# The first units of a fused adjacency-attention and layer-norm kernel, in another order

## The edit

Block 2's norms come from roots, as those of blocks 0 and 1, and half of its sums of squares are ScalarE's, half VectorE's; GpSimd scales block 2 right behind its sums of squares of block 5. Unit 0's cosines make all high passes first, which need `xhi` alone. VectorE makes `xhi` of block 1 in place of ScalarE, does the masks of unit 0 ahead of the sums of squares of blocks 3 and 4, and the Newton steps, the largest norm and the common scale behind the masks of unit 1 or in unit 2. `acc` of blocks 0 and 1 takes the factor `frow` when the first sum of a transposed tile is added, in place of when it is first written. The warm-up of TensorE has 9 matmuls in place of 12, and the first loads stand in another order.

```diff
-    WARM = 12
+    WARM = 9
...
         SCALED = {1: 2, 2: 3, 5: 4, 9: 5, 14: 6, 20: 7}
         FIRST = 2
+        ROOTS = 3
...
             load_x(0)
             load_x(1)
+            load_x(2)
             sp.dma_start(wrow[:, :], wt[:, :]).then_inc(s_w, 16)
             load_xt(0)
             sp.dma_start(bcol[:, :], b.rearrange("(o n) -> o n", o=1).to_broadcast([P, 1])).then_inc(s_b, 16)
-            load_x(2)
+            load_D(units[0])
             load_x(5)
+            load_xt(1)
             load_x(3)
             load_x(6)
-            load_D(units[0])
-            load_xt(1)
             load_x(4)
             load_x(7)
             load_X(units[1])
...
             def scaled(J):
-                if J == FIRST:
+                if J < ROOTS:
+                    pool.wait_ge(s_nrm, 4 * ROOTS)
+                if J == ROOTS:
                     pool.wait_ge(s_newton, 11)
                 pool.wait_ge(s_xT, J - 1)
...
             for J in range(LATER, NB):
                 sums_of_squares(J)
+                if J == LATER:
+                    scaled(FIRST)
             for g in range(UNITS):
-                if g in SCALED:
+                if g in SCALED and SCALED[g] > FIRST:
                     scaled(SCALED[g])
-                if g == 1:
+                if g == 2:
                     sums_unscaled()
...
             def sums_of_squares(J):
                 act.wait_ge(s_x[J], 16)
-                for m in range(C * J, C * J + (2 if J == 0 else C)):
+                for m in range(C * J, C * J + (C if J == 1 else 2)):
...
             sums_of_squares(1)
             act.wait_ge(s_ssqA, 2)
             rooted(block_of(1))
+            sums_of_squares(2)
+            act.wait_ge(s_ssqA, 3)
+            act.wait_ge(s_ssq2, 1)
+            rooted(block_of(2))
             operand(0, accD[:, :])
             table_of(ACT.Tanh, 1)
...
-                    if g == 0 and h == 0:
-                        operand(1, accX[:, :])
...
                 if g == 0:
                     value(0, TZ[:, 0, :])
+                if g == 1:
                     value(1, TZ[:, 1, :])
-                if g == 1:
                     operand(2, TZ[:, 0, :])
                     value(2, TZ[:, 1, :])
...
-            def first_sums_of_squares():
-                dve.wait_ge(s_x[0], 16)
-                for m in range(2, C):
-                    done = nc.vector.tensor_tensor_reduce(squares[:, m, :], xrow[:, m, :], xrow[:, m, :], 1.0, 0.0,
+            def half_sums_of_squares(J, signal):
+                dve.wait_ge(s_x[J], 16)
+                if J:
+                    dve.wait_ge(s_ssq0, 1)
+                for c in range(2, C):
+                    m = C * J + c
+                    done = nc.vector.tensor_tensor_reduce(squares[:, c, :], xrow[:, m, :], xrow[:, m, :], 1.0, 0.0,
                                                           ALU.mult, ALU.add, accum_out=ssq[:, m:m + 1])
-                done.then_inc(s_ssq0, 1)
+                done.then_inc(signal, 1)
+
+            def operand_high(J, psum):
+                dve.wait_ge(s_xT, J + 1)
+                nc.vector.tensor_copy(flat(xhi[:, block_of(J), :]), psum).then_inc(s_hi, 1)
...
             def rest_of_norms():
-                rest = slice(C * FIRST, NC)
+                rest = slice(C * ROOTS, NC)
                 i32 = mybir.dt.int32
-                dve.wait_ge(s_ssqV, C * (LATER - FIRST))
+                dve.wait_ge(s_ssqV, C * (LATER - ROOTS))
...
             nc.vector.memset(epsc[:, :], EPS).then_inc(s_eps, 1)
-            first_sums_of_squares()
-            for J in range(FIRST):
-                dve.wait_ge(s_root, J + 1)
-                norms(block_of(J), 4 * J)
-                scaled(J)
-                if J == 0:
-                    centred_weights()
-                    operand(0, accD[:, :])
-            sums_of_squares(2)
-            sums_of_squares(3)
+            half_sums_of_squares(0, s_ssq0)
+            dve.wait_ge(s_root, 1)
+            norms(block_of(0), 0)
+            scaled(0)
+            half_sums_of_squares(2, s_ssq2)
+            dve.wait_ge(s_root, 2)
+            norms(block_of(1), 4)
+            scaled(1)
+            operand(0, accD[:, :])
+            dve.wait_ge(s_root, 3)
+            norms(block_of(2), 8)
+            centred_weights()
+            operand_high(1, accX[:, :])
             operand(1, accX[:, :])
...
                 part = flat(acc[:, block_of(t.k), :])
                 dve.wait_ge(s_aggX, t.q + 1)
                 dve.wait_ge(s_acc, t.addX)
-                nc.vector.tensor_tensor(part, accX[:, :], part, ALU.add).then_inc(s_acc, 1)
+                if t.k < FIRST and t.a == t.k + 1:
+                    dve.wait_ge(s_rows, 1)
+                    nc.vector.scalar_tensor_tensor(part, part, frow[:, 0:1], accX[:, :], ALU.mult, ALU.add) \
+                        .then_inc(s_acc, 1)
+                else:
+                    nc.vector.tensor_tensor(part, accX[:, :], part, ALU.add).then_inc(s_acc, 1)
...
             def add_D(t):
                 part = flat(acc[:, block_of(t.a), :])
                 dve.wait_ge(s_aggD, t.g + 1)
-                if t.a < FIRST:
-                    if t.a == 0:
-                        dve.wait_ge(s_rows, 1)
-                    nc.vector.tensor_scalar(part, accD[:, :], frow[:, 0:1], None, ALU.mult).then_inc(s_acc, 1)
-                else:
-                    nc.vector.tensor_copy(part, accD[:, :]).then_inc(s_acc, 1)
+                nc.vector.tensor_copy(part, accD[:, :]).then_inc(s_acc, 1)
...
+                    if g == 2 and h == 1:
+                        common_scale()
...
                     if g == 0 and h == 0:
-                        sums_of_squares(4)
+                        sums_of_squares(3)
                 if g == 0:
                     largest_weight()
+                    sums_of_squares(4)
+                if g == 1:
+                    operand(2, TZ[:, 0, :])
+                    add_D(units[0])
                     rest_of_norms()
                     largest_norm()
-                if g == 1:
-                    common_scale()
-                    operand(2, TZ[:, 0, :])
...
+            def first_cosines():
+                right = block_of(0)
+                pe.wait_ge(s_hi, 1)
+                for c in range(C):
+                    nc.tensor.matmul(S[:, c, :], xhi[:, c, :], flat(xhi[:, right, :]), start=True, stop=False)
+                pe.wait_ge(s_lo, 1)
+                for c in range(C):
+                    nc.tensor.matmul(S[:, c, :], xhi[:, c, :], flat(xlo[:, right, :]), start=False, stop=False)
+                    done = nc.tensor.matmul(S[:, c, :], xlo[:, c, :], flat(xhi[:, right, :]), start=False, stop=True)
+                    if c % 2 == 1:
+                        done.then_inc(s_S, 1)
+                    if c == 1:
+                        transpose_x(1, accX[:, :])
+
...
-                    if c == 1 and t.g == 0:
-                        transpose_x(1, accX[:, :])
...
-                if t is not None:
+                if g:
                     cosines(t)
+                else:
+                    first_cosines()
...
                 if g == 1:
                     whole_D(p1)
-                    sum_of_norms()
...
+                if g == 2:
+                    sum_of_norms()
...
```

More of the change, by code:

```diff
@@ L120, in adj_attention_layernorm @@
         s_ssq0 = sem("s_ssq0")
+        s_ssq2 = sem("s_ssq2")
         s_newton = sem("s_newton")
@@ L660, in sums_of_squares @@
                 for m in range(C * J, C * J + C):
-                    n = m - C * FIRST
+                    n = m - C * ROOTS
                     if n == 2:
-                        dve.wait_ge(s_ssq0, 1)
+                        dve.wait_ge(s_ssq2, 1)
                     if n >= C:
@@ L712, in largest_norm @@
                 dve.wait_ge(s_newton, 11)
-                dve.wait_ge(s_nrm, 8)
+                dve.wait_ge(s_nrm, 4 * ROOTS)
                 nc.vector.tensor_tensor(norm[:, :], ssq[:, :], rn[:, :], ALU.mult).then_inc(s_gmax, 1)
@@ L819, in _ @@
                     reciprocal_of_std(slice(0, C * LATE), 1)
-                if p2 is not None and p2.closes and p2.g < UNITS - 1:
+                if p2 is not None and p2.closes and 0 < p2.g < UNITS - 1:
                     add_D(p2)
```

## The computation

```python
def _L0_gnn_ref(x, A_shape, W, bias, b):      # x: 4096 x 128, A_shape: 4096 x 4096
    y = jnp.linalg.norm(x, axis=-1, keepdims=True)
    A = x @ x.T / (y @ y.T)
    A = A * b
    A = jnp.tanh(A / 8.0) * 8.0
    A = jnp.exp(A) * A_shape
    A = A / jnp.sum(A, axis=-1, keepdims=True)
    x = A @ x
    return x @ W.T + bias

x = _layernorm(x + _L0_gnn_ref(x, adj, W, bias, b), axis=-1)
```

## The kernel as it stood

| | |
|---|---|
| median of 3 runs | 339.4 us (339.25 to 339.42) |
| profiled execution, its own time | 339.54 us |
| its span in the profile | 337.8 us |
| granted TensorE clock | full speed in all 40 slices |
| busy: TensorE matmuls (PE) | 319.7 us, 95% |
| busy: TensorE weight loads (PEld) | 171.1 us, 51% |
| busy: VectorE (DVE) | 246.6 us, 73% |
| busy: ScalarE (ACT) | 255.1 us, 76% |
| busy: GpSimd (POOL) | 278.7 us, 83% |
| chain of waits, by engine | PE 64%, ACT 11%, POOL 10%, DVE 9%, issue 5% |

### Profiler output for the unedited kernel

The page is one execution under the profiler, slowest core; times in us unless marked ns, Lnnn a source line. Parts: engine busy times, 40 slices in busy tenths (PEclk is TensorE's granted clock), DMA queues, the critical chain, the costliest instruction groups (busy, mean ns, idle before and its releaser), DMA issues.

```text
span 337.8 us, 4815 instructions
## 1 busy us (share of the span) xinstructions
PE 319.7 (95%) x1652; PEld 171.1 (51%) x1652; DVE 246.6 (73%) x362; ACT 255.1 (76%) x424; POOL 278.7 (83%) x200
## 2 busy tenths in 40 slices
PE   6689999999999999999999999989999999999994
PEld 6445544545555445554555444444545455464564
DVE  3998876579657776479768388695768678787776
ACT  5857968658885978678968759786959669778595
POOL 2821179979899999999999999999998978879745
PEclk9999999999999999999999999999999999999999
DMA  7999863996398399976589897879989987914006
GB/s 210 408 390 422 352 257 66 332 376 252 69 338 340 62 245 362 287 322 266 162 246 367 201 404 263 188 277 277 370 243 340 293 329 227 310 33 93 2 2 248
DMA packets 63480, 86.43 MB, mean 256 GB/s; under 512 B 51552, under 2 KB 52320, under 8 KB 55264
## 3 DMA queue, kind: packets, MB, share of 16 engines
q1 hardware_dynamic: 63312, 86.06, 76.2%
q10 hardware_dynamic: 144, 0.07, 0.1%
HBM read 71.43 MB, written 2.10 MB: 218 GB/s over the span
## 4 chain that ended last, share of the span: by engine, by line
PE 64%; ACT 11%; POOL 10%; DVE 9%; issue 5%; POOLq 0%; DVEq 0%
PE S L911 17%; PE accX L988 6%; PE accX L999 6%; PE accX L989 6%; PE accD L970 6%; PE accD L962 5%; PE accD L964 5%; PE TZ L935 5%; POOL DL L425 4%; ACT S L513 4%; POOL XSL L406 3%; DVE M L769 3%; ACT S L515 2%; PE accD L948 2%; ACT XH L522 2%
## 5 line engine op out<-in xcount | busy, mean ns | idle before, releaser
L425 POOL TENSOR_TENSOR DL<-M,DH 128x1024 f16<-128x1024 f32 x64 | 136.4, 2131 | 5.9 <-ACT DH L537 2.7
L513 ACT ACTIVATE S<-S,scale 128x1024 f32<-128x1024 f32 x72 | 78.4, 1089 | 53.9 <-PE S L911 53.9
L760 DVE SCALAR_TENSOR_TENSOR M<-S,M 128x1024 f32<-128x1024 f32 x56 | 68.4, 1221 | 51.6 <-ACT S L515 51.5
L769 DVE SCALAR_TENSOR_TENSOR M<-S,M 128x1024 f32<-128x1024 f32 x72 | 87.6, 1216 | 15.6 <-ACT S L515 15.5
L515 ACT ACTIVATE S<-S 128x1024 f32<-128x1024 f32 x72 | 72.6, 1008 | 2.3
L418 POOL CAST DH<-M 128x1024 f16<-128x1024 f32 x52 | 53.9, 1037 | 23.0 <-DVE M L769 20.6
L911 PE MATMUL S<-xhi 128*128 128x512 f16 x144 | 54.7, 380 | 6.3 <-DVE M L769 4.6
L406 POOL TENSOR_TENSOR XSL<-M,XSH 128x1024 f16<-128x1024 f32 x24 | 51.2, 2135 | 5.1 <-ACT XSH L530 5.1
L911 PE MATMUL S<-xhi,xlo 128*128 128x512 f16 x144 | 54.6, 379 | 0.0
L911 PE MATMUL S<-xlo,xhi 128*128 128x512 f16 x144 | 54.6, 379 | 0.0
L962 PE MATMUL accD<-DH,vH 128*128 128x512 f16 x128 | 48.5, 379 | 1.4 <-POOL DH L418 1.4
(11 more groups left out here) (122 smaller groups left out, 351.5 us busy)
## 6 DMA issues: line engine op xcount, KB each, us to landing
M<-in_adj SPq DMA_DIRECT2D x64, 1024.0 KB, 7.2
xrow<-in_x SPq DMA_DIRECT2D x8, 256.0 KB, 4.7
xT<-in_xt SPq DMA_DIRECT2D x8, 256.0 KB, 7.6
out<-xrow SPq DMA_DIRECT2D x7, 256.0 KB, 2.1
XH<-XSH SPq DMA_TRANSPOSE x12, 4.3
XL<-XSL SPq DMA_TRANSPOSE x12, 4.3
out<-xrow SPq DMA_DIRECT2D x3, 64.0 KB, 1.9
wrow<-in_wt SPq DMA_DIRECT2D x1, 64.0 KB, 3.2
```

The source lines that it names most:

```text
L425: nc.gpsimd.tensor_tensor(DL[t.d % 2][:, part, :], M[slot(t.tileD)][:, part, :], DH[t.d % 2][:, part, :], ALU.subtract).then_inc(s_LD, 1)
L513: nc.scalar.activation(half, half, ACT.Tanh, scale=scale[:, :]).then_inc(s_tanh, 1)
L760: nc.vector.scalar_tensor_tensor(tile, S[:, part, :], PSCALE, tile, ALU.mult, ALU.mult) \
L769: nc.vector.scalar_tensor_tensor(tile, S[:, part, :], PSCALE, tile, ALU.mult, ALU.mult) \
```

## Forecast, written ahead of the run

TensorE, hardly stopping from about 21 us, was taken as the bound, so an earlier dense stretch shortens the kernel. The terms summed to 2.4 to 3 us, less a little for later VectorE waits: 336.8 us, range 335.7 to 338.9.

## On the chip

Run time went down by 0.56%.

The changed kernel took 337.38 us (median of 5 runs, 336.96 to 337.95) against 339.4 us before: ratio 0.9944, 95% interval 0.9933 to 0.9955, so 1.5 to 2.3 us faster. The profiled execution, the fastest of the five, took 336.96 us with a span of 335.2 us, 2.6 us less than the span before. TensorE's sum of busy time is 319.0 us (319.7 before).

The account below looks back on a forecast made before the run.

Parts of the forecast that it names:

- VectorE's path to unit 1's masks: VectorE before unit 1's masks: Newton steps and largest norm leave it, some 1.4 us is added; masks 3.9 us earlier.
- Dense TensorE: TensorE from about 21 us: busy 37.73 of 39 us to 60, so an earlier start shortens the kernel if others follow.
- The shorter warm-up: TensorE's start: three matmuls less of twelve free 5.20 x 3/12 = 1.3 us, the scaled block being ready by then.
- The Newton steps behind unit 1's masks: VectorE after unit 1's masks: unit 2's first mask only 1.5 us earlier, yet TensorE keeps about 3 us.
- the strongest way to no gain: First 40 us: transfers limit, unit 1's tiles land no earlier, moved Newton steps and scale delay unit 2; time 339.6 us.
- GpSimd: GpSimd's first unit: gains some 2.4 us.

## Looking back

### Why the prediction was right, and where its sum was off

The forecast was 336.8 us, 2.6 us faster, in 335.7 to 338.9, from a sum of 2.4 to 3 us; measured were 337.38 us, 2.0 us faster by the medians. In the profiled execution the span fell by 2.6 us.

**The main cause** is VectorE's path to unit 1's masks, as forecast. Those masks free the cosines' PSUM banks for unit 2, so TensorE waits for them. They were forecast 3.9 us earlier and came 4.21 us (first mask) and 3.29 us (the other three) earlier. Of the 4.21 us, 3.16 were there at unit 0's first mask, behind which the sums of squares had moved; from that mask to unit 1's first VectorE took 6.12 in place of 7.17 us, since 3.08 us of Newton steps had left this stretch and about 2 us of sums of squares had come in.

Putting the Newton steps back ahead of unit 1's masks, with the load of x's block 5 ahead of unit 0's tile, made the kernel take 341.28 us. Its two fastest runs, at a mean granted clock of 1.0, took 339.73 and 340.33 us. The profiled run took 341.11 us; less the 1.7 us that its clock cost, by an estimate from its cosine matmuls, it would be 339.4 us, so the gain is gone without that loss too. In its trace unit 2's cosines began at 25.54 us, against 22.14 us as changed and 25.59 us before. Putting the sums of squares back ahead of unit 0's masks, with 12 warm-up matmuls, made it 341.25 us, and 339.15 us in its fastest run, with unit 2's cosines at 25.44 us. Either alone takes the whole gain away by the medians, so their shares can't be added up: each lets VectorE or ScalarE be late for unit 1, and in the traces TensorE then stands still for 2.1 to 2.6 us and runs on at half its rate. Neither is a plain return to the order before: in the new order of loads VectorE also waited 0.87 us for GpSimd's sums in the first, and 1.24 us for x's block 3 in the second. So they show that the old places do not work in the new kernel, and not what each move is worth by itself. As an estimate, 339.4 us less the 0.87 us leaves 338.5 us with the Newton steps at their old place, 1.2 us over the changed kernel.

**Dense TensorE.** The forecast took TensorE to be nearly full from about 21 us on, so that an earlier start is kept to the end. That holds from unit 2's sums on: they come 2.60 us earlier, unit 4's cosines 2.60 and the last matmuls 2.58 us. It does not hold from 21 us: of 3.45 us at unit 2's cosines, 0.85 were lost again by unit 2's sums. And with 12 warm-up matmuls in the changed kernel unit 2's cosines began 1.46 us later, of which 0.38 us were left at unit 4. In the chain of waits of the changed kernel VectorE stands from unit 1's second mask to 29.8 us, and TensorE from there on.

**The shorter warm-up** was counted with 1.3 us, a quarter of the 5.20 us that 12 matmuls took. This term is the one that failed. With 12 warm-up matmuls and all else as changed the kernel took 337.30 us (337.19 to 337.59) against 337.38 us (336.96 to 337.95). In that run's trace unit 0's first mask was 1.1 us later; 0.39 us of that were gone at unit 1's first mask, the wait for unit 1's second tile took up 0.42 us more (0.41 in place of 0.83 us), and 0.38 us were left at unit 4. In the kernel before, 9 warm-up matmuls alone gave 339.16 us, 0.2 us less than that kernel took beside it: in the profiled execution four transposes took 1.11 us, against 0.60 us with 12. Nor is 1.3 us a fixed price: 12 matmuls took 4.36 to 5.49 us in four traces and 9 took 3.88 to 4.21 us in four others, so that the first transposes began at 6.62 to 7.69 us with 12, and at 6.41 to 6.67 us with 9.

**The Newton steps behind unit 1's masks** were to leave unit 2's first mask 1.5 us earlier and TensorE 3 us. Measured were 1.26 us and 2.6 us. TensorE had 3.45 us in hand at unit 2's cosines and lost 0.85 us up to unit 2's sums, most of it in waits for VectorE's low fp16 parts of unit 1's transposed tile, which free the PSUM banks of the next transposes. VectorE was late with them because of the Newton steps (24.93 to 27.98 us), the common scale behind unit 2's second mask (31.44 to 32.2 us), and earlier the tile.

**Transfers** were named as the strongest way to no gain: unit 1's tiles landing no earlier. That way was partly real: the tile of unit 1's second mask landed at 20.2 us and held VectorE for 0.83 us; its load, 11.52 us, is the longest piece of the chain of waits in the first 42 us. With block 7's load moved behind the tile, and 12 warm-up matmuls, one execution had the mask and unit 4's cosines 0.37 us earlier; but the medians of that move (337.81 us with 9 warm-up matmuls, 337.43 us with 12) are no lower. With 12, three of the 12 runs took 339.8 to 340.5 us at a mean granted clock of 0.987 to 0.992; with 9, that the slow runs are those with a half-rate start is argued from one trace.

**GpSimd** was to gain 2.4 us at its first unit: its first cast moved from 40.91 to 38.46 us, 2.45 us.

**What stays open.** Why the medians differ by 2.0 us where the profiled spans differ by 2.6 is not shown: the profiled execution is the fastest of five, and the other four have no trace. One possible reason, that some of those four started at half rate, as two of the four traces with 9 warm-up matmuls did, is not shown either. The high passes first, block 2's roots and the new order of loads were not undone alone.

### What to carry to other kernels

Ask for each microsecond freed at the start which wait takes it up next: here 1.1 us of an earlier first mask shrank to 0.3 us by the mask that waits for a tile to land. Work that only later stages need (here norms of later blocks and a scale) belongs behind the operations that feed the engine that sets the time. Before warm-up matmuls are cut, look in several traces at how long the first real matmuls take behind them.

### What the runs showed of the hardware that I had not expected

- **The rate of TensorE at the start is not the granted clock's column.** In a run with 9 warm-up matmuls the cosines of unit 0 went at 0.43 us per 512 columns until about 11.6 us and at 0.22 us afterwards, in windows whose granted clock reads 1.00. These are the two levels, 1.2 and 2.4 GHz (512 columns at 1.2 GHz are 0.427 us). The Trainium skill, "TensorE: Matmul & The Clock Gate", section "Wait — 56ns, not 53.3ns?", gives 426.7 and 215.7 ns from start to start for the two; this trace agrees.
- **The moment at which the rate rises differs from run to run.** With the same 9 warm-up matmuls TensorE was at the full rate by its first transposes at 6.42 us in the changed kernel's trace (four in 0.66 us), and still at half at 11 us in the trace of the kernel with block 7's load moved. The same 12 warm-up matmuls took 4.36 us in one trace, where their records stand 0.21 us apart up to about 5.4 us and 0.11 us afterwards, and 5.49 us in another, where they stand 0.21 us apart to the end. The same page of the Trainium skill, Part 1, section "What's actually happening", says that the number of slow matmuls varies between runs of one kernel; these traces agree. That section puts the cost at under 1% of a typical span. Here the runs of the kernel with block 7's load moved and 9 warm-up matmuls lay in two groups, 1.2 to 2.3 us or 0.4 to 0.7% apart, within that figure but about as much as the whole change gave; that the rate at the start parts the groups is argued from the one trace, of the slow group.
- **The clock fell after two waits of TensorE that the reordered kernels brought, but not after a third.** With the Newton steps put back, TensorE stood still for 2.60 us ahead of unit 2's cosines, did three matmuls at the full rate, and then had a granted clock of 0.57 to 0.58 from 26 to 30 us; with the sums of squares put back, a wait of 2.12 us was followed by 0.50 from 16 to 18 us. With block 7's load moved and 9 warm-up matmuls, a wait of 2.13 us, ahead of unit 1's second half of cosines, was followed by matmuls at the full rate (0.22 us start to start), so the length of the wait alone does not decide it.
- **A load put behind a larger one came late.** With unit 0's tile (1 MB) issued ahead of it, x's block 5 (256 KB) was used by GpSimd at 11.98 in place of 8.26 us; with the load of block 5 put back ahead of that tile, in the run with the Newton steps put back, at 9.34 us. The late landing held up nothing in the changed kernel: the Newton steps, which need block 5's sums, had moved back to 24.93 us and began without a wait.
